# A dense expert mixture made sparse by sorting rows into slots of one expert, and worked chunk by chunk together with the second attention

### What is the reference?

```python
# L0_ffn: top-1 of 8 experts, on layernormed rows, expert matrices 256x256
logits = xt @ router_w + router_b
gate = max(softmax(logits)); idx = argmax(...)
out_all = einsum('th,ehd->ted', xt, expert_w) + expert_b
y = gate[:, None] * out_all[token, idx]
# L1_attn: sequence length 1, so the Toeplitz product is t_zero alone
xn = rms_norm(x)
u, v = silu(xn @ u_w.T + u_b), silu(xn @ v_w.T + v_b)      # 256 -> 512
out = (u * (t_zero * v)) @ o_w.T + o_b + x                  # 512 -> 256
# L1_ffn: top-1 of 8 experts again, 256 -> 1024 -> 256 with relu
...
x = x + _L0_attn_ref(_layernorm(x)); x = x + _L0_ffn_ref(_layernorm(x))
x = x + _L1_attn_ref(_layernorm(x)); x = x + _L1_ffn_ref(_layernorm(x))
```

### What does the change do?

The first mixture becomes sparse too. Stage A computes, for each chunk, layernorm statistics, logits, the choice, the gate, the rank of each row within its expert, and the row's destination; GpSimd scatters the rows, with their gate and norm, into DRAM regions, one per expert. 39 slots of 128 rows of one expert each are then fetched, 4 slots to a chunk, 10 chunks. One pipeline of 14 iterations works chunk k's first mixture (fp32 matmuls with one expert's weights), chunk k-2's u and v, chunk k-3's projection, and chunk k-4's second logits, choice, ranks and scatter, on the same iteration. Rows stay in slot order throughout; rows that only pad a slot are sent out of bounds. The last loop has 39 slots, with row addresses read from a table. In `attention` the DMAs that filled `order` go, and two VectorE ops change place. Experts 0 to 3 of the last stage are loaded during the pipeline.

```diff
-SLOTS = NT + NX
+SLOTS = NT + NX - 1
+NCH = (SLOTS + CT - 1) // CT
+REGION = S + P
 # attention
-                if n >= 4:
-                    for i in range(fills, min(fills + 2, SLOTS)):
-                        sp.dma_start(order[P * i:P * i + P, :], d["c_fill"]).then_inc(filled, 16)
...
-                op(12, acc, acc, None, plus, 4)
-                op(13, acc, acc, None, plus, 5)
                 add(n - 2, 0, "back_pe", "res1")
                 add(n - 2, 1, "back_pe", "res1")
+                op(12, acc, acc, None, plus, 4)
                 if on(n - 2):
                     stats(n - 2, 2)
+                op(13, acc, acc, None, plus, 5)
 # tail, stage A on GpSimd
+            def send_a(c):
+                pool.wait_ge(s["dest_a"], c + 1)
+                for t in range(CT):
+                    send(order1, pay1[:, CT * c + t, :], dest_1, CT * c + t, "sent_a")
+            for k in range(NC + 2):
+                if k + 1 < NC:
+                    add_in(k + 1)
+                if k < NC:
+                    small_a(k)
+                if 0 <= k - 2 < NC:
+                    send_a(k - 2)
 # tail, TensorE: dense mixture out, pipeline in
-            for i in range(NT):
...
-                for q in range(4):
-                    to, cols = bank[4 * (i % 2) + q][:, :], slice(512 * q, 512 * q + 512)
-                    for k in range(EH):
...
-                        pe.matmul(to, a[0], w[0], start=(k == 0), stop=False)
-                        pe.matmul(to, a[0], w[1], start=False, stop=False)
-                        mm = pe.matmul(to, a[1], w[0], start=False, stop=(k == EH - 1))
+            def turn_b(c):
+                pe.wait_ge(s["rows_b"], c + 1)
+                pe.wait_ge(s["evac_a"], NC)
+                after(pe, s["lo_b"], c)
+                after(pe, s["evac_c"], c - 2)
+                turn(lambda t: rows_b[:, t, :], tiles_of(c), "turned_b")
+            def uv(c, q):
+                n = P * tiles_of(c)
+                if q == 0:
+                    pe.wait_ge(s["lo_b"], c + 1)
...
+                after(pe, s["u_act"], 8 * c + q - 1)
...
+                for k in range(EH):
+                    hi, lo = [w[:, j, k, m * P:(m + 1) * P] for w in (uv_hi, uv_lo)]
+                    a_hi, a_lo = [a[:, c % 2, k, 0:n] for a in (rt_hi, rt_lo)]
+                    pe.matmul(bank[2 + q % 2][:, 0:n], hi, a_hi, start=(k == 0), stop=False)
+                    pe.matmul(bank[2 + q % 2][:, 0:n], hi, a_lo, start=False, stop=False)
+                    mm = pe.matmul(bank[2 + q % 2][:, 0:n], lo, a_hi, start=False, stop=(k == EH - 1))
+            def y0(c, i):
...
+                pe.wait_ge(s["xs0_act"], 2 * c + i + 1)
+                after(pe, s["y0_dve"], 2 * c + i)
+                after(pe, s["part_c"], c - 4)
...
+                for n in pair_slots(c, i):
+                    e = pe.value_load(owner_i[0][0:1, n:n + 1], min_val=0, max_val=NX - 1)
+                    for k in range(EH):
+                        mm = pe.matmul(bank[5][:, E * (n % 2):E * (n % 2) + E], xt_0[:, n % 2, k, :],
+                                       ew_x[:, k, bass.ds(e, 1), :].rearrange("p x n -> p (x n)"),
+                                       start=(k == 0), stop=(k == EH - 1))
+            def ranks_c(c):
+                pe.wait_ge(s["picked_c"], c + 1)
+                after(pe, s["y0_dve"], 2 * min(c + 5, NCH))
+                ranks(bank[5], tiles_of(c), "ranks_c")
+            for k in range(NCH + 4):
+                u = k - 2
+                if on(u):
+                    turn_b(u); uv(u, 0); uv(u, 1)
+                if on(k - 3):
+                    project(k - 3)
+                if on(k):
+                    xs0(k, 0)
+                if on(u):
+                    uv(u, 2); uv(u, 3)
+                if on(k - 4):
+                    turn_c(k - 4)
+                if on(k):
+                    y0(k, 0)
+                if on(u):
+                    uv(u, 4); uv(u, 5)
+                if on(k):
+                    xs0(k, 1)
+                if on(k - 4):
+                    logits_c(k - 4)
+                if on(u):
+                    uv(u, 6); uv(u, 7)
+                if on(k):
+                    y0(k, 1)
+                if on(k - 4):
+                    ranks_c(k - 4)
 # tail, VectorE in the same iterations
+            for k in range(NCH + 4):
+                u = k - 2
+                if on(u):
+                    dve.wait_ge(s["hi_b"], u + 1)
...                                       # rt_lo = bank - rt_hi, then lo_b
+                if on(k - 4):
+                    norm_c(k - 4)
+                if on(k - 3):
+                    result(k - 3)
+                if on(u):
+                    gated(u, 0); gated(u, 1)
+                if on(k):
+                    l0(k, 0)
+                if on(k - 4):
+                    choose(1, c, bank[5], tiles_of(c), "c", tokens[...])
+                if on(u):
+                    gated(u, 2); gated(u, 3)
+                if on(k):
+                    l0(k, 1); moments_b(k)
+                if on(k - 4):
+                    place(c, bank[5], tiles_of(c), "c", dest_2[...], pay2[...], True)
+            tables(1)
+            def l0(c, i):
+                dve.wait_ge(s["y0_pe"], 2 * c + i + 1)
...
+                for n in pair_slots(c, i):
+                    e = dve.value_load(owner_i[0][0:1, n:n + 1], min_val=0, max_val=NX - 1)
+                    ins = V.tensor_tensor(y_0[...], bank[5][...], eb[:, bass.ds(e, 1), :]..., ALU.add)
+                ins.then_inc(s["y0_dve"], 1)
...
+                for n in pair_slots(c, i):
+                    V.scalar_tensor_tensor(out=x1[...], in0=y_0[...], scalar=now[:, E + 2:E + 3], in1=now[:, 0:E], ...)
```

More of the change, by code:

```diff
@@ L78, in shape_constants, with attention @@
     }
-def attention(nc, d, x, ident, pair, bank, order, filled):
+def attention(nc, d, x, ident, pair, bank):
     with ExitStack() as ctx:
@@ new lines, in tail, with piece @@
+        ow = sb("ow", MC, E)
+        last = shared("last", 2 * E + 2 * (PAY - E) + 2 * E + 2 * F + 2 * E)
+        x1 = sb("x1", 4, CT, E)
+        uv_whole = shared("uv_whole", 2, EH, D1)
+        pay2 = sb("pay2", 2, CT, PAY)
+        in1 = sb("in1", CT, PAY1)
+        rows_0 = sb("rows_0", 2, E)
+        xt_0 = sb("xt_0", 2, EH, P)
+        rows_b = sb("rows_b", CT, E)
+        y_0 = sb("y_0", 2, E)
+        part = [0]
+        def piece(n):
+            part[0] += n
+            return last[:, part[0] - n:part[0]]
@@ L867, in tail @@
+        in_n = [piece(E) for b in range(2)]
+        in_r = [piece(PAY - E) for b in range(2)]
+        res = [piece(E) for b in range(2)]
+        h_rows = piece(F)
+        h_t = piece(F).rearrange("p (f n) -> p f n", f=FC)
+        xn_t = piece(E).rearrange("p (k n) -> p k n", k=EH)
+        y_b = piece(E)
         ub = sb("ub", MC)
@@ L888, in tail @@
[L888 to L892, removed]
+        stat = sb("stat2", CT, 6)
+        stat_c = sb("stat_c", CT, 6)
+        mv_a = sb("mv_a", NT, 2)
+        mv_b = sb("mv_b", NCH * CT, 2)
+        mv_c = sb("mv_c", NCH * CT, 2)
+        ve = [sb(f"ve{i}", NCH * CT) for i in range(3)]
+        sc = [sb(f"sc{i}", NCH * CT) for i in range(6)]
+        cc = [sb(f"cc{i}", NCH * CT) for i in range(3)]
@@ L898, in tail @@
+        ge = sb("ge", SLOTS, NX)
+        gd = sb("gd", SLOTS, NX)
         owner = sb("owner", SLOTS)
[L899 to L911, removed]
+        row = sb("row", SLOTS)
@@ new lines, in tail, with ints @@
+        dest = sb("dest", CT)
+        tokens = sb("tokens", NCH * CT)
+        def ints(name, p, *shape):
+            return ctx.enter_context(nc.sbuf_tensor(name, [p, *shape], I32))
+        dest_1 = ints("dest_1", P, NT)
+        dest_2 = ints("dest_2", P, NCH * CT)
+        toki = ints("toki", P, 2)
+        owner_i = [ints(f"owner_i{i}", 1, SLOTS) for i in range(2)]
+        row_i = [ints(f"row_i{i}", 1, SLOTS) for i in range(2)]
+        fill_i = [ints(f"fill_i{i}", 1, NX) for i in range(2)]
@@ L934, in after @@
+        in1_in = [s[f"in1_{c}"] for c in "abcd"]
         def after(eng, what, value):
@@ L1004, in _, with fill @@
-            fetch(0, 0, True)
-            fetch(1, 1, True)
-            with sp.Fori(1, SLOTS // 2) as pair:
-                for b in range(2):
-                    fetch(2 * pair + b, b, False)
+                small_in(lng[:, i, :], d[name].rearrange("(k p) -> p k", p=P), "e2_in")
+            small_in(b1[:, :, :], d["L1_ffn_b1"].rearrange("x (f p) -> p x f", p=P), "e2_in")
+            def fill(i, to, what, done):
+                sp.wait_ge(s["tables"], i + 1)
+                for e in range(NX):
+                    r = sp.value_load(fill_i[i][0:1, e:e + 1], min_val=0, max_val=NX * REGION - P)
+                    sp.dma_start(to[bass.ds(r, P), :], d[what]).then_inc(s[done], 16)
@@ new lines, in _ @@
+            fill(0, order1, "c_fill1", "fill_1")
+            sp.wait_ge(s["trash_in"], 32)
```

(226 more changed lines are left out.)

750 lines of the change are left out of this document (338 added, 412 removed).

### What did one profiled run look like?

One profiled execution on the slowest core, in us unless ns is written; L12 is line 12 of the kernel. 1 busy time (PEld: TensorE's weight loads), 2 busy tenths in 40 slices (PEclk: granted clock), 3 DMA queues, 4 the chain that ended last, 5 costly groups with the idle time before them and its releaser, 6 DMA issues. The chain is left out here.

```text
span 2687.1 us, 29472 instructions
## 1 busy us (share of the span) xinstructions
PE 2348.2 (87%) x9260; PEld 1703.0 (63%) x9261; DVE 1715.0 (64%) x2667; ACT 1169.2 (44%) x2005; POOL 1384.6 (52%) x1023
## 2 busy tenths in 40 slices
PE   4578999999999999999999998869998996299997
PEld 3245766766766666666666666767776785166665
DVE  3787788778788788788788788165775433022222
ACT  4445555556565565565565553230002331133332
POOL 2776767766767766767767766051123221511111
PEclk9679999999999999999999999957998986699999
DMA  5211212221212121111121111040001001621111
GB/s 162 79 51 40 71 40 67 63 71 48 70 52 62 57 79 53 58 59 55 32 71 56 32 40 32 12 112 0 1 1 63 1 1 63 232 90 47 46 45 27
DMA packets 106414, 150.42 MB, mean 56 GB/s; under 512 B 30076, under 2 KB 64048, under 8 KB 105520
## 3 DMA queue, kind: packets, MB, share of 16 engines
q1 hardware_dynamic: 99632, 127.80, 16.0%
q0 software_dynamic: 6656, 21.05, 2.1%
HBM read 83.46 MB, written 26.62 MB: 41 GB/s over the span
## 5 line engine op out<-in xcount | busy, mean ns | idle before, releaser
L420 PE MATMUL bank<-mp_w,hid 128*128 128x256 f32 x2048 | 452.3, 379 | 0.0
L420 PEld LDWEIGHTS bank<-mp_w,hid 128*128 128x128 f32 x2048 | 388.7, 190 | 54.4
L341 PE MATMUL bank<-xt,at_w 128*128 128x512 f32 x768 | 375.1, 629 | 44.1 <-DVE cosv L673 41.3
L747 DVE TENSOR_TENSOR double<-double,tu 128x1024 f32<-128x1024 f32 x320 | 392.4, 1226 | 18.5 <-DVE double L747 1.4
L468 ACT ACTIVATE cosv<-bank,bt 128x512 f32<-128x512 f32 x192 | 130.4, 679 | 392.4 <-PE bank L341 379.4
L341 PEld LDWEIGHTS bank<-xt,at_w 128*128 128x128 f32 x768 | 147.6, 199 | 229.5 <-issue 142.5
L531 ACT ACTIVATE hid<-bank,fcb 128x512 f32<-128x512 f32 x256 | 173.4, 689 | 171.1 <-PE bank L401 170.4
L399 PE MATMUL bank<-xt_hi,fc_hi 128*128 128x512 f32 x512 | 223.0, 436 | 18.5 <-ACT hid L531 9.7
L688 DVE TENSOR_TENSOR x<-x,bank 128x512 f32<-128x512 f32 x128 | 84.7, 682 | 241.0 <-PE bank L420 237.4
L401 PE MATMUL bank<-xt_hi,fc_lo 128*128 128x512 f32 x512 | 208.0, 406 | 0.0
L400 PE MATMUL bank<-xt_lo,fc_hi 128*128 128x512 f32 x512 | 208.0, 406 | 0.0
(11 more groups left out here) (223 smaller groups left out, 5243.2 us busy)
## 6 DMA issues: line engine op xcount, KB each, us to landing
rol<-ring SPq DMA_DIRECT2D x96, 448.0 KB, 3.4
filt<-c_filter SPq DMA_DIRECT2D x32, 512.0 KB, 4.0
order<-c_fill SPq DMA_DIRECT2D x40, 258.0 KB, 3.2
arena<-L_ffn_W SPq DMA_DIRECT2D x8, 1024.0 KB, 6.3
arena<-L_ffn_W POOLq DMA_DIRECT2D x8, 1024.0 KB, 6.9
rol<-ring SPq DMA_DIRECT2D x192, 32.0 KB, 3.0
rows<-order SPq DMA_DIRECT2D x40, 130.0 KB, 2.1
rows<-order SPq DMA_DIRECT2D x40, 128.0 KB, 2.2
```

The source lines that it names most:

```text
L341: mm = pe.matmul(C[i % 2], at_w[:, k, j, P * e:P * e + P], xt1[:, k, :], start=(k == 0), stop=(k == EH - 1))
L420: mm = pe.matmul(D[b][:, t * E:(t + 1) * E], hid[:, f, at:at + P], mp_w[:, f, :], start=False, stop=(t == 1 and f == FC - 1))
L747: V.tensor_tensor(o, i0, i1, f).then_inc(s["ham_step"], 1)
```

### How fast was the old version?

| what | us |
|---|---|
| median of 3 runs (2688.36 to 2692.04) | 2691.64 |
| the profiled execution's own time | 2688.84 |
| its span in the trace | 2687.1 |
| PE busy in the span | 2348.2 (87%) |
| DVE busy | 1715.0 (64%) |
| ACT busy | 1169.2 (44%) |
| POOL busy | 1384.6 (52%) |
| last work of the four layers ends | about 1743 |
| dense mixture begins | about 1841 |
| second attention begins | about 2038 |
| first slot's matmuls | about 2330 |

### Did it help?

| what | before | after |
|---|---|---|
| median us (4 runs each) | 2691.84 | 2629.74 |
| range | 2688.36 to 2693.2 | 2629.55 to 2630.88 |
| span of the profiled execution | 2687.1 | 2627.7 |
| PE busy | 2348.2 (87%) | 2201.6 (84%) |

What follows compares the result with a forecast made beforehand. The prediction took TensorE to bound each stage behind the four layers. Its terms, 12 + 420 + 15 - 489 - 8 = -50 us, gave 2641 us, between 2575 and 2710 us.

Steps and rivals of the forecast that it cites:

- What the first four layers gain or lose I put at zero: Four layers ahead of the mixtures: moved ops and missing fills were taken to change the time by zero.
- The routing of the first mixture: Stage A, between the layers and the first mixture: choice, ranks, scatters, tables and first fetch add 12 us.
- GpSimd's work: Stage A: four scatters per chunk, one per 1.3 us, some 5 us beside the adds already there, partly hidden.
- The pipeline: All 14 iterations: 6 full at 40 us, 4 with parts missing at 33, 4 at the ends at 12; 420 us.
- placement at 15: After the last chunk of the pipeline: placement shrinks to 15 us, as most scatters are done by then.
- -54 forecast: Mixture, second attention and placement: 420 us and 15 us in place of the 489 us replaced.
- its main wait: End of each full iteration: TensorE waits about 8 us while VectorE drains, takes statistics, places and splits; floor 30 us.
- the first two iterations: Start of the pipeline: iterations at its ends were taken at 12 us each.
- the six full ones: Middle of the pipeline: 6 full iterations were taken at 40 us each, above a floor of 30 us.
- The last loop: Final loop over slots: one slot less saves 8 us.
- the slot at 8.25 us: Final loop: each slot goes at 8.25 us, from 34 records per slot and 1242 records in 310 us.
- The route to a slower kernel: Full iterations 48 us, others 38 and 15, pipeline 500 us, TensorE's clock falling in gaps: 2722 us; chance of slower 0.15.

### Why the total came out near the forecast, and why most of its terms did not

**Main cause.** The 62 us were not gained by the sparse mixture or the pipeline. They came from the four layers ahead, where the residual add on VectorE was moved two ops (of 1.2 us) earlier and its statistics one. That edit alone, on the old kernel with its dense mixture, took 2627.0 us against 2692.3; the changed kernel without that edit took 2691.4, ratio 0.9998 (0.9989 to 1.0008). The add (L688) empties the PSUM banks, TensorE's result memory, that the next transposes (L292) write. TensorE waited 2 us for it, 28 times, 54.7 us between 200 and 1700 us, and this wait is gone. It isn't all net gain. Over the whole of the layers TensorE's idle time fell from 185.8 to 143.6 us: 57 less for the add, 12 more for another VectorE result (L341 for cosv), and a few us more at others. The other 21.6 us of the layers' 64 are time of its matmuls, the same 5968 records in 1534.7 instead of 1556.3 us. That is the clock as far as the windows show it: behind every second of the gaps looked at, the granted clock was 0.63 or 0.65 for 4.6 us, and 1.00 at these transposes without the gap.

**"What the first four layers gain or lose I put at zero": this step failed.** It was the largest gain, -63.8 us. The forecast gave no reason for the zero. VectorE was busy 80% of 200 to 1700 us in the kernel before and TensorE 94%, so VectorE looked like an engine with time to spare. An in-order engine that isn't the bottleneck still sets when a buffer comes free, and what had to be asked was who waits for the add. The page of the kernel before answers it, in its list of costliest groups (busy us, mean ns | idle time ahead of it):

```profile
L292 PE MATMUL bank<-ident,xn 128*128 128x128 f32 x512 | 74.4, 293 | 94.7 <-DVE x L688 63.0
```

The other suspect, 40 DMAs taken out of the layers, is cleared: issued later in the old kernel, they changed nothing (ratio 1.0001).

**The routing of the first mixture was put at 12 us more and took 76.1 more.** The step mis-sized is the one that added up GpSimd's work, some 5 us of scatters per chunk, and called it partly hidden. Work wasn't the limit: each chunk went around a closed loop through four engines. GpSimd waited for the destinations of chunk k-2 before it would do the add and norm of the next chunks, and TensorE's ranks for those destinations stood behind transposes that needed that same norm. A turn was 21.3 us, of which GpSimd waited 12.0, and TensorE, idle between bursts, ran at 0.50 of its clock all the time. With the scatters one iteration later, most chunks took 10 to 11.5 us and the kernel 2573.0 us, 57 less. So this wait made most of the miss of 64 us. The stage still took 21.7 us more than before (121.3 us against 99.6) and not 12; from the last scatter to the first matmul of the mixture alone, in which the tables are made and the first rows fetched, 16.4 us went by.

**The pipeline was put at 420 us and placement at 15; together they moved -45.0 us against -54 forecast.** The stage came out near its forecast, and its main wait was read rightly. The pipeline took about 414 us (first transposes at 1853.6, last ranks at 2267 to 2268), but in part because two misses met: the first two iterations, put at 24 us, took 49.5 (to 1903.1), and the six full ones, put at 240 us, took 219.3 (1966.0 to 2185.3). One full iteration, put at 40 us with 8 us of waiting, took 37.2: TensorE waited 2.1 us for VectorE to read the first mixture's result, then 5.1 for statistics, placement and split. Taking the 2.8 us of placement out of that tail, into the next iteration behind the split, cut the kernel by 21.0 us, to 2608.7. Placement behind the pipeline took 30 us and not 15: eight filling DMAs with addresses loaded from memory go out one per 1.3 us, then land, and only then are the first rows fetched, which takes 5.2 us.

**The last loop was put at -8 us, for one slot less, and moved -26.7.** The step held the slot at 8.25 us. The row it went by gives 8.5 (1242 records at 34 a slot are 36.5 slots in 310 us; 8.24 is TensorE's busy time), and two slots of the old loop took 16.7 us, 8.35 each. In the old kernel every second slot's transposes waited for their rows, because SyncE asked for them behind a wait for VectorE's end of an earlier slot. In the changed kernel they are asked for one slot earlier, and a slot takes 8.0 us. The old kernel with that order, and SyncE's loop written out for it, took 2675.7 us, 15.5 less than 2691.2 beside it; the two weren't parted. With one slot (8.0) that explains 23.5 of the 26.7; the rest wasn't isolated, and the earlier loading of weights wasn't tried.

**Sum.** Missed terms of -64 and -19 met missed terms of +64 and +9. The time came out 11 us from the forecast, and faster as forecast, by luck: without the moved add the same kernel is no faster than the old one. The route to a slower kernel, an iteration of 48 us, didn't come: the ops were as short as taken, and the delay sat in the stage ahead. The clock did fall in the gaps, as that route had it: it was 0.81 over the pipeline (1850 to 2270 us), with the full iterations still under 40 us.

### What carries over to other kernels?

When a change moves ops on an engine with time to spare, ask who waits for each moved op; 2.5 us per iteration on VectorE were worth 2.4% here (65 us), more than the sparse mixture and its pipeline brought in their own stretch (45 us). When an in-order engine waits for a result of chunk k-2 before it does what chunk k+1 needs, follow the wait around all engines until it closes, and give it one more iteration of distance. Test each part of a large change by itself: a good total hid a part that was worth nothing, and two further small moves worth 57 and 21 us, each measured alone; the two together weren't run.

### What did the runs show of the hardware that was not expected?

TensorE's clock fell behind short gaps between bursts. Windows of the changed kernel (TensorE, its weight loads, VectorE, ScalarE and GpSimd busy, granted clock, DMA, GB/s), two stretches that follow the 5 us gap at an iteration's start, and what comes after the first:

```profile
2003.00:2008.00 5.00, 4.62 (x11) 3.65 (x12) 1.62 (x5) 2.40 (x5) 3.64 (x9) 0.50 0.06 21
2008.00:2016.00 8.00, 8.00 (x37) 6.87 (x36) 0.00 (x0) 3.03 (x5) 4.80 (x4) 0.93 0.32 120
...
2041.00:2046.00 5.00, 5.00 (x13) 3.84 (x13) 0.79 (x3) 2.91 (x6) 3.59 (x9) 0.50 0.04 10
```

The 12 matmuls behind the gap start 0.43 us apart instead of 0.23, so the gap costs another 2.4 us after it has ended. With the gap cut to 2.55 us by the moved placement, and 2.1 us of idling a burst earlier, the spacing behind it was still 0.43. The Trainium skill, "TensorE: Matmul & The Clock Gate", section "HAM oscillation — how this bites in real kernels", tells of kernels that fall back to the lower clock in the gaps between bursts and pay for it in the next one; these traces agree, at 0.50 and 0.43 us.

A scatter of 128 rows keeps GpSimd for 0.97 us and the next one starts 1.28 us after it, but the last one's data took 3.25 us more to land, in the changed kernel's chain of waits:

```profile
2245.65 0.97 POOL order L1429
2246.93 3.25 DMA order<-pay,dest
```

The Trainium skill, "Perfetto Trace Analysis", section "DMA Instruction — SWDGE (GPSIMD)", says that such an instruction's end in the profile is when its descriptors are written, and not when the data has moved; the trace agrees.
